# Sixty-four slots a picture: the limit ahead of the weight in every slot, attention's exponentials at the end of the slot before, a new plan around the scan, and a loop over eight pictures

## The chip, the cores and the metric

The kernel runs on one core of a Trainium2 chip. The core has five engines with a program of their own each: TensorE (PE, matrix products), VectorE (DVE), ScalarE (ACT), GpSimd (POOL) and SyncE (SP, which here only issues transfers). They wait for each other by semaphores. What counts is the time of one execution on the device in microseconds.

## The reference, cut to what matters

64 pictures of 64 x 64 pixels and 64 channels are computed, each by itself:

```python
h = tokenizer(x)                      # 256 tokens of 64 numbers a picture, by attention over 4 x 4 pixels
h = h + mamba(layernorm(h))           # a selective scan forward and backward, 16 states, 256 steps
h = h + ffn(layernorm(h))

def ffn(x):                           # 8 heads
    q = (x @ Wq) * DIM ** -0.5
    # product keys: the 16 best of 64 keys twice, then the 16 best of the 16 x 16 sums
    scores, ind = pk(x)               # softmax over the 16
    k = einsum('bnhk,bnhkd->bnhd', scores, keys_table[ind])
    v = einsum('bnhk,bnhkd->bnhd', scores, values_table[ind])
    sim = where(causal, einsum('bihd,bjhd->bhij', q, k), neg)
    out = einsum('bhij,bjhd->bhid', softmax(sim), v)
    return out @ Wo                   # over all heads

def scan(u, delta, A, Bm, Cm, D):     # once forward, once backward
    h = exp(delta * A) * h + delta * u * Bm      # step by step, 128 channels x 16 states
    y = einsum('bdn,bn->bd', h, Cm) + D * u
```

## The kernel before, in words

**Two ways to read the tables.** For four heads ("gathered") GpSimd fetches the 16 chosen rows of each token from memory. For the four "dense" heads the whole table of 4096 rows a head goes past TensorE: 64 **slots** a picture, 16 to a head, 256 table rows each. Of each row and token a slot computes the weight, which is nearly always nothing, and multiplies the table by it.

**A slot s** has these steps, on an even or an odd PSUM bank (`zd_ps[s % 2]`):
- `o`: PE writes a first product of the slot into the bank (`overs`, L1018).
- `l`: ACT makes a limit of it in place (`over_limit`, L1255, a Relu of 128 x 512).
- `z`: PE adds the exponents (`exponents`, L1031). It waits for `l`.
- `w`: ACT takes the exponential, which gives the weights (`weights`, L1262).
- `d`: PE multiplies the table's rows by the weights (`product_part`, L1008, four matmuls).

**A picture** is in work over several periods. A period is 64 rows of a table, one slot in each. Names that begin with `F.` belong to the tokenizer and the scan of a later picture, `S.` to the key search of the next, `g` sums the gathered rows, `a0` to `a7` are the eight heads of causal attention with the stages 0 (queries and values), 3 (scores, and on DVE their maxima), 4 (exponentials on ACT), 5 (transposed, copied) and 6 (times the values, added up on DVE). The digit behind the sign is the picture's lead: `F.sc+2` belongs to the picture two ahead.

**The order of the work** is written out by hand: PE_ORDER, ACT_ORDER, DVE_ORDER and SP_ORDER hold for each engine 64 rows, and an engine runs through them from left to right without ever changing it. A row of PE reads

```text
21 z20+0 o21+0 d19+0 g1.2+0
```

so that slot 21 on PE is `z20`, `o21`, `d19`. ACT's row of that slot was `w20 l21 a0.4`. What PE did can be seen by others only through one semaphore, `slot_step`, which `o` alone counts up:

```python
mm(zd_ps[s % 2][:], pick_b[:, 1, :], moving[r][:], start=True, stop=True,
   skip_group_check=True).then_inc(slot_step, 1)
```

so that a reader of a PE step waits for the first `o` behind it: `w20` and `l21` both wait for `o21`, and the maxima of `a0.3`, which stands at the end of slot 20's row on PE, wait for `o21` too.

**Other names of the prediction.** On ACT, `F.sc` (L1171), `F.xd` (L1190), `F.dt0` and `F.dt1` (up to L1187) are small steps ahead of the scan, and `F.dc0` to `F.dc7` the scan's decays, four exponentials of 128 x 255 each (L1196). On DVE, `F.dl` (L1556 to L1560) makes the scan's step sizes, `F.B0` to `F.B3` its inputs (L1567), `F.sf` and `F.sb` are four scans each forward and backward (L1579), `F.C` multiplies the states (L1588 and L1590); `S.e0` to `S.e7` write one-hot lists (L1804, and L1809 in six of them), which PE's `S.E0` to `S.E3` read (L995), two of them for one `S.E`; `S.R0` to `S.R7` work out the rows that GpSimd fetches (L1709, L1713, and L1719 and L1721 in every other); `S.pr1` (L1665 to L1672) is what `R0` reads. `a2.5` on DVE is the reciprocal of the sums that ACT's exponentials leave (L1831), `a2.6` adds up (L1838).

**The loop.** The first periods and the last are written out; between them each engine runs a loop, with 29 iterations of two periods in it (GpSimd 31).

Of the kernel before, what the change touches and what calls it, by code (L numbers as in the profile page):

```python
# [182 lines left out]
39 w38+0 l39+0 S.cp+1 F.dt0+2
40 w39+0 F.xd+2 l40+0 F.dt1+2
41 w40+0 a2.5+0 l41+0 F.dc0+2
42 w41+0 S.E0+1 l42+0 S.mi1+1
43 w42+0 a3.0+0 l43+0
44 w43+0 l44+0 F.dc1+2
45 w44+0 l45+0 F.dc2+2
46 w45+0 l46+0 a3.4+0  # L190
47 w46+0 l47+0 F.dc3+2
48 w47+0 l48+0 k2+0 F.dc4+2 a3.5+0 K2+0
49 w48+0 l49+0
50 w49+0 l50+0 F.dc5+2 S.E1+1
51 w50+0 l51+0 a4.0+0
52 w51+0 l52+0 S.wg+1
53 w52+0 l53+0 F.dc6+2
54 w53+0 l54+0 F.dc7+2
55 w54+0 a4.4+0 l55+0
56 w55+0 a4.5+0 l56+0  # L200
57 w56+0 l57+0
58 w57+0 l58+0 S.hi2+1
59 w58+0 l59+0 a5.0+0
60 w59+0 l60+0
61 w60+0 l61+0
62 w61+0 l62+0 a5.4+0
63 w62+0 l63+0 S.mi2+1
# [8 lines left out]
5 a6.3-1 S.n0+1 S.n1+1 S.lo3+0 S.R7+0  # L216
6 F.rf+2 a6.5-1
7 a6.6-1 S.T0+1
8 
9   # L220
# [49 lines left out]
59 S.R3+1 a5.3+0  # L270
60 
61 S.wb0+1 S.e5+1 a5.5+0
62 S.R4+1 S.lo2+1 S.R5+1
63 S.wb1+1 S.R6+1
# [116 lines left out]
def build(nc, x, wkvT, lnkv, wqT, lnq, projE, w_inT, w_x, w_xT, w_dtT, b_dt, a_log, d_skip,  # L391
# [4 lines left out]
    with ExitStack() as ctx:  # L396
# [407 lines left out]
        @block.gpsimd  # L804
        def _(pool):
            def gather_image(b, k):
                for u in range(PARTS):
# [17 lines left out]
            with pool.Fori(0, (IMAGES - 2) // 2) as i:  # L825
                gather_image(i * 2 + 1, 1)
                gather_image(i * 2 + 2, 0)
            gather_image(IMAGES - 1, 1)
# [3 lines left out]
        def _(pe):  # L832
# [273 lines left out]
            with pe.Fori(0, (IMAGES - 6) // 2) as i:  # L1106
                period(i * 2 + 3, 1)
                period(i * 2 + 4, 0)
            for b in range(IMAGES - 3, IMAGES + 1):
# [816 lines left out]
```

## Time and profile before

| | before |
|---|---|
| time, median of 3 runs (lowest to highest) | 11875.98 us (11864.46 to 11879.08) |
| the profiled execution | 11876.72 us |
| its span | 11874.9 us |
| mean granted clock of PE | 0.984 of full speed |
| PE busy | 11007.4 us, 93% of the span |
| DVE busy | 10210.0 us, 86% |
| ACT busy | 7850.5 us, 66% |
| POOL busy | 8452.9 us, 71% |

The time is that of the whole execution, and the span lies 1.8 us below it. A busy share is a mean over a period whose parts differ: where the scan stands (slots 40 to 60 or so) DVE is far busier than in the other slots. An engine that has little idle time on the whole can still have it where others wait, and so the rows below go by stretches of one picture. A row of such a stretch gives its start and end, its length, the busy time and the number of instructions of PE, PE's weight loads, DVE, ACT and POOL, then the granted clock of PE as a share of full speed (1.00 is 2.4 GHz, 0.50 is 1.2 GHz), the share of the transfer engines and GB/s.

### The profile page before, as it was taken

Reading aid. Unit: us, or ns where it says so; the run is one execution under the profiler, and the core shown is the slowest. Engines: PE = TensorE matmul, PEld = TensorE weight load, DVE = VectorE, ACT = ScalarE, POOL = GpSimd, SP = SyncE. Lnnn points to the kernel's source line nnn. Section 1 sums busy time; section 2 is a strip of 40 time slices with the busy share of each in tenths; the row PEclk is TensorE's granted clock in tenths of the full one; section 3 lists DMA queues with packets and bytes.
Section 4 is the critical chain, followed back from the end, with each engine's and each line's share of the span. In section 5 each row is a group of like instructions: output and inputs, shape, how many; then the busy total and the mean of one; then the engine's idle time right before and its main releaser. Section 6 shows DMA issues by size and latency. Waiting matters only on the chain.

```text
span 11874.9 us, 263894 instructions
## 1 busy us (share of the span) xinstructions
PE 11007.4 (93%) x70396; PEld 9141.7 (77%) x70396; DVE 10210.0 (86%) x42192; ACT 7850.5 (66%) x17926; POOL 8452.9 (71%) x8196
## 2 busy tenths in 40 slices
PE   3999999999999999999999999999999999999999
PEld 2777777777777777777777777777777777777777
DVE  6889898898898898888988988988988889889883
ACT  2666666666666666666666666666666666666665
POOL 0677777777777777777777777777777777777776
PEclk6999999999999999999999999999999999999999
DMA  2566565565565565665655655656656556556554
GB/s 63 155 175 176 161 175 168 168 178 162 169 181 160 173 177 161 175 172 164 177 166 171 178 160 172 181 158 175 175 163 175 171 166 176 162 171 180 158 169 136
DMA packets 1651836, 1975.58 MB, mean 166 GB/s; under 512 B 336238, under 2 KB 1125870, under 8 KB 1649902
## 3 DMA queue, kind: packets, MB, share of 16 engines
q1 hardware_dynamic: 1387950, 1418.48, 40.8%
q0 software_dynamic: 262144, 537.40, 16.8%
q8 instruction: 663, 10.86, 0.4%
q14 instruction: 1079, 8.84, 0.2%
HBM read 1881.20 MB, written 73.40 MB: 165 GB/s over the span
## 4 chain that ended last, share of the span: by engine, by line
PE 54%; DVE 30%; issue 8%; ACT 5%; DMA 1%; DVEq 1%; POOL 0%; SPq 0%; ACTq 0%; POOLq 0%
PE bank L1008 15%; PE bank L1044 9%; DVE decay L1579 8%; PE bank L1031 6%; PE bank L1018 5%; DVE decay L1588 5%; PE bank L891 4%; ACT bank L1255 3%; DVE onehot L1804 3%; DVE apart L1709 3%; PE bank L972 2%; PE bank L995 2%; DVE decay L1590 2%; DVE row_f L1713 2%; PE bank L1060 2%
## 5 line engine op out<-in xcount | busy, mean ns | idle before, releaser
L819 POOL DMA_INDIRECT gath<-in_table_dram,rowsT x8192 | 8452.7, 1032 | 3394.1 <-issue 2468.8
L1008 PE MATMUL bank<-weight,rowtab 128*128 128x256 f32 x16384 | 4250.9, 381 | 0.0
L1262 ACT ACTIVATE weight<-bank 128x512 f32<-128x512 f32 x4096 | 2440.8, 596 | 2735.7 <-PE bank L1018 2703.2
L1008 PEld LDWEIGHTS bank<-weight,rowtab 128*128 128x128 f32 x16384 | 3109.6, 190 | 762.5 <-issue 20.2
L1255 ACT ACTIVATE bank<-bank,seventeen 128x512 f32<-128x512 f32 x4096 | 2711.1, 662 | 14.7 <-PE bank L1018 11.6
L1044 PEld LDWEIGHTS bank<-spread,gath 128*128 128x128 f32 x16384 | 2157.1, 192 | 148.6 <-issue 15.7
L1044 PE MATMUL bank<-spread,gath 128*128 128x96 f32 x16384 | 2112.5, 272 | 5.7 <-DMA gath<-in_table_dram,rowsT 5.7
L1031 PE MATMUL bank<-moving,pick_b 96*128 96x512 bf16 x4096 | 1580.1, 386 | 468.5 <-ACT bank L1255 399.3
L1018 PE MATMUL bank<-moving,pick_b 96*128 96x512 bf16 x4096 | 1557.7, 380 | 0.0
L1579 DVE TENSOR_TENSOR_SCAN decay<-decay,wide 128x256 f32<-128x256 f32 x2048 | 1238.0, 670 | 3.4
L1031 PEld LDWEIGHTS bank<-moving,pick_b 96*128 96x128 bf16 x4096 | 436.8, 107 | 908.6 <-ACT bank L1255 745.2
L1196 ACT ACTIVATE decay<-delta,a_neg 128x255 f32<-128x255 f32 x2048 | 868.3, 505 | 131.9 <-DVE mx L1560 131.9
L1838 DVE SCALAR_TENSOR_TENSOR acc<-bank,rrow,acc 128x64 f32<-128x64 f32 x1024 | 241.0, 277 | 823.8 <-PE bank L1018 750.5
L1588 DVE TENSOR_TENSOR decay<-decay,wide 128x512 f32<-128x512 f32 x1024 | 660.6, 687 | 17.1 <-DMA wide<-states 14.6
L1804 DVE TENSOR_TENSOR onehot<-keys_b,idx_b 128x1024 bf16<-128x1024 bf16 x1024 | 657.9, 689 | 0.0
L938 PE MATMUL bank<-decay,ident 128*128 128x256 f32 x2048 | 543.9, 394 | 69.5 <-DVE decay L1590 69.5
L891 PEld LDWEIGHTS bank<-wkv,pix 128*128 128x128 f32 x4096 | 523.6, 193 | 100.5 <-issue 90.1
L891 PE MATMUL bank<-wkv,pix 128*128 128x130 f32 x4096 | 553.4, 279 | 5.3 <-ACT pix L1156 3.1
L1709 DVE TENSOR_TENSOR apart<-pair_row,fin_p 128x400 f32<-128x400 f32 x1024 | 540.0, 568 | 4.2
L1713 DVE TENSOR_REDUCE row_f<-apart 128x16 f32<-128x800 f32 x512 | 504.9, 986 | 17.5
L1809 DVE TENSOR_TENSOR onehot<-onehot,count_b 128x1024 bf16<-128x1024 bf16 x768 | 496.9, 688 | 13.3
L1018 PEld LDWEIGHTS bank<-moving,pick_b 96*128 96x128 bf16 x4096 | 403.1, 98 | 85.7 <-issue 2.5
(268 smaller groups left out, 16966.3 us busy)
## 6 DMA issues: line engine op xcount, KB each, us to landing
rowtab<-in_tableD_dram SPq DMA_DIRECT2D x2048, 256.0 KB
wide<-states SPq DMA_DIRECT2D x512, 512.0 KB
moving<-keyspace SPq DMA_DIRECT2D x4096, 64.0 KB
gath<-in_table_dram,rowsT POOLq DMA_INDIRECT x8192
moving<-keyspace SPq DMA_DIRECT2D x4096, 32.0 KB
pix<-in_x_dram SPq DMA_DIRECT2D x504, 256.0 KB
keyspace<-split SPq DMA_DIRECT2D x256, 256.0 KB, 3.4
out_dram<-acc SPq DMA_DIRECT2D x64, 64.0 KB
```

Of the source, the lines that this page charges most:

```text
L819: pool.indirect_dma_start(out=gath[:, u % RING, j, :], out_offset=None, in_=table, in_offset=bass.IndirectOffsetOnAxis(ap=rowsT[k][:, col: ...
L891: last = mm((scan_ps, misc)[c % 2][:, (n - n0) * KVW:(n - n0 + 1) * KVW], pix[:, n * TOK + t * P:n * TOK + (t + 1) * P], wkv[:], start=Tru ...
L1008: mm(dense_ps[:, 0:TOK], rowtab[:, r, s % 2 * 2 + half, :], weight[s % 2][:, half * TOK:(half + 1) * TOK], start=(s % 16 == 0 and half == ...
L1018: mm(zd_ps[s % 2][:], pick_b[:, 1, :], moving[r][:], start=True, stop=True, skip_group_check=True).then_inc(slot_step, 1)
L1031: mm(zd_ps[s % 2][:], pick_b[:, 0, :], moving[s % KEY_RING][:], start=False, stop=True, skip_group_check=True)
L1044: mm(sums_ps[:, col:col + STREAM], gath[:, u % RING, j, :], flat[:, col:col + STREAM], start=True, stop=True)
L1255: af(zd_ps[s % 2][:], zd_ps[s % 2][:], ACT.Relu, scale=-BIG, bias=seventeen[:, 0:1]).then_inc(over_ready, 1)
L1262: ins = af(weight[s % 2][:], zd_ps[s % 2][:], ACT.Exp, scale=-1.0)
L1579: ins = v.tensor_tensor_scan(d[:, one], d[:, one], j[:, one], 0.0, ALU.mult, ALU.add)
L1588: last = v.tensor_tensor(hs[:, n], hs[:, n], quarter[q][:, n], ALU.mult)
L1709: last = v.tensor_tensor(apart[:, r], pair_row[:, u, :].unsqueeze(1).to_broadcast([P, TOPK // 2, PAIRS]), fin_p[:, u, r].unsqueeze(2).to_b ...
L1804: ins = v.tensor_tensor(hot[:, h], keys_b[:], mine[:, h].unsqueeze(1).to_broadcast([P, KEYS, TOPK]), ALU.is_equal)
```

## The change

1. **ACT's pair.** In each row `l` stands ahead of `w`. PE's steps wait accordingly: a new semaphore, `weight_ready`, is counted up by every `w`, and `o` and `d` wait on it; before, both inferred from a limit behind it that the weight was done.
2. **Other ACT items** stand behind the pair and not within it (`F.sc`, `F.xd`, `F.kv2` and others).
3. **Exponentials of attention** (`a0.4`, `a1.4`, `a3.4`, `a4.4`, `a7.4`) move from behind a limit to the end of the row before that, so that they stand ahead of it.
4. **The decays.** Eight items of four exponentials become sixteen of two (`F.dx0` to `F.dx15`), spread over rows 41 to 54.
5. **DVE's plan.** `a2.5` stands ahead of `e0`, `F.dl` ahead of `e1`, `a2.6` ahead of `R0`; `a3.5`, `a3.6` and `a4.3` ahead of scan items of their rows; `R2`, `R3`, `e4` and `e5` move behind the scan; `R4` to `R6` and `wb1` move into rows 6 to 8 of the next period.
6. **The loop** has 7 iterations of eight periods on all engines, and what is left over is written out.

The arithmetic, the transfers, PE's order and SP's order stay. The diff, cut:

```diff
+TURN = 8
+TURNS = (IMAGES - 6) // TURN
...
 ACT_ORDER
-20 w19+0 l20+0
-21 w20+0 l21+0 a0.4+0
+20 l20+0 w19+0 a0.4+0
+21 l21+0 w20+0
...
 DVE_ORDER
-41 S.e1+1
-42 F.dl+2 a2.5+0 S.R0+1 a2.6+0
+41 F.dl+2 S.e1+1
+42 a2.6+0 S.R0+1
...
-                    pe.wait_ge(over_ready, b * SLOTS + s + 2)
+                    pe.wait_ge(weight_ready, b * SLOTS + s + 1)
...
-                wait(pe, over_ready, b * SLOTS + s)
+                wait(pe, weight_ready, b * SLOTS + s - 1)
...
-                if name[:2] == "dc":
-                    q, r = int(name[2]) // 2, int(name[2]) % 2
-                    if name == "dc0":
+                if name[:2] == "dx":
+                    half = int(name[2:])
+                    q, r, n0 = half // 4, half // 2 % 2, half // 4 * 4 + half % 2 * 2
+                    if half == 0:
                         act.wait_ge(delta_ready, a + 1)
-                    for n in range(q * 4, q * 4 + 4):
+                    for n in range(n0, n0 + 2):
...
-                    last.then_inc(decay_ready, 1)
+                    if half % 2 == 1:
+                        last.then_inc(decay_ready, 1)
...
-                ins = af(weight[s % 2][:], zd_ps[s % 2][:], ACT.Exp, scale=-1.0)
-                if isinstance(b, int) and b == IMAGES - 1 and s == SLOTS - 1:
-                    ins.then_inc(over_ready, 1)
+                af(weight[s % 2][:], zd_ps[s % 2][:], ACT.Exp, scale=-1.0).then_inc(weight_ready, 1)
...
-            with act.Fori(0, (IMAGES - 6) // 2) as i:
-                period(i * 2 + 3, 1)
-                period(i * 2 + 4, 0)
+            with act.Fori(0, TURNS) as i:
+                for j in range(TURN):
+                    period(i * TURN + 3 + j, (3 + j) % 2)
                 new_period()
-            for b in range(IMAGES - 3, IMAGES + 1):
+            for b in range(3 + TURNS * TURN, IMAGES + 1):
```

On ACT, from slot 20 to slot 22: `weight` is a slot's `w`, `bank` its `l`, and `prob,rowsum` are the two exponentials of `a0.4`. Before:

```order
L1262 ACTIVATE weight<-bank 128x512
L1255 ACTIVATE bank<-bank,seventeen 128x512
L1259 REGISTER_ALU
L1262 ACTIVATE weight<-bank 128x512
L1255 ACTIVATE bank<-bank,seventeen 128x512
L1292 ISA
L1293 ACTIVATE prob,rowsum<-bank,negmax 128x128
L1294 ACTIVATE prob,rowsum<-bank,negmax 128x256
L1259 REGISTER_ALU
L1262 ACTIVATE weight<-bank 128x512
L1255 ACTIVATE bank<-bank,seventeen 128x512
```

And in the changed kernel:

```order
L1261 ACTIVATE bank<-bank,seventeen 128x512
L1268 ACTIVATE weight<-bank 128x512
L1296 ISA
L1297 ACTIVATE prob,rowsum<-bank,negmax 128x128
L1298 ACTIVATE prob,rowsum<-bank,negmax 128x256
L1260 REGISTER_ALU
L1261 ACTIVATE bank<-bank,seventeen 128x512
L1268 ACTIVATE weight<-bank 128x512
```

The pair is turned round, and the exponentials stand ahead of slot 21's limit, where before they stood behind it.

On ACT, slots 45 and 46, with `decay` for the scan's decays and `prob` for `a3.4`. Before:

```order
L1262 ACTIVATE weight<-bank 128x512
L1255 ACTIVATE bank<-bank,seventeen 128x512
L1196 ACTIVATE decay<-delta,a_neg 128x255 x4
L1259 REGISTER_ALU
L1262 ACTIVATE weight<-bank 128x512
L1255 ACTIVATE bank<-bank,seventeen 128x512
L1292 REGISTER_ALU
L1293 ACTIVATE prob,rowsum<-bank,negmax 128x128
L1294 ACTIVATE prob,rowsum<-bank,negmax 128x256
```

And in the changed kernel:

```order
L1261 ACTIVATE bank<-bank,seventeen 128x512
L1268 ACTIVATE weight<-bank 128x512
L1201 ACTIVATE decay<-delta,a_neg 128x255 x4
L1296 REGISTER_ALU
L1297 ACTIVATE prob,rowsum<-bank,negmax 128x128
L1298 ACTIVATE prob,rowsum<-bank,negmax 128x256
L1260 REGISTER_ALU
L1261 ACTIVATE bank<-bank,seventeen 128x512
L1268 ACTIVATE weight<-bank 128x512
L1201 ACTIVATE decay<-delta,a_neg 128x255 x2
```

The limit of slot 46 now stands behind both exponentials and so behind the maxima that they wait for.

On DVE, slots 40 to 42, from the end of `pr1`: `onehot` is `e1` and then `e2` and `e3`, `delta`, `du` and `mx` are `F.dl`, `rrow` is `a2.5`, `apart` and `row_f` are `R0`, `acc` is `a2.6`. Before:

```order
L1672 TENSOR_TENSOR pair_row<-pair_row,pos 128x400
L1804 TENSOR_TENSOR onehot<-keys_b,idx_b 128x1024 x2
L1809 TENSOR_TENSOR onehot<-onehot,count_b 128x1024 x2
L1556 TENSOR_SCALAR delta<-bank,bdt 128x256
L1557 TENSOR_TENSOR delta<-delta,dlog 128x256
L1558 TENSOR_TENSOR du<-delta,uz 128x256
L1560 COPY mx<-du 128x1
L1830 REGISTER_ALU
L1831 RECIPROCAL rrow<-rowsum 128x2
L1709 TENSOR_TENSOR apart<-pair_row,fin_p 128x400 x2
L1713 TENSOR_REDUCE row_f<-apart 128x16
L1835 REGISTER_ALU
```

And in the changed kernel (the reciprocal stands ahead of `e0` and is not in this piece):

```order
L1676 TENSOR_TENSOR pair_row<-pair_row,pos 128x400
L1560 TENSOR_SCALAR delta<-bank,bdt 128x256
L1561 TENSOR_TENSOR delta<-delta,dlog 128x256
L1562 TENSOR_TENSOR du<-delta,uz 128x256
L1564 COPY mx<-du 128x1
L1808 TENSOR_TENSOR onehot<-keys_b,idx_b 128x1024 x2
L1813 TENSOR_TENSOR onehot<-onehot,count_b 128x1024 x2
L1839 REGISTER_ALU
L1842 SCALAR_TENSOR_TENSOR acc<-bank,rrow,acc 128x64 x2
L1713 TENSOR_TENSOR apart<-pair_row,fin_p 128x400 x2
L1717 TENSOR_REDUCE row_f<-apart 128x16
```

`F.dl` went ahead of `e1`, and `a2.6` ahead of `R0`.

## Rows read from the trace of the kernel before

**Rows 1.** Waits of PE: what waited for what, total us, times, longest.

```profile
PE bank L1031 <- ACT bank L1255: 399.3, 752, 1.0
...
PE bank L1031 <- issue: 62.8, 49, 2.7
```

**Rows 2.** A line of DVE that runs once a picture, its first and last start.

```profile
L1594 DVE TENSOR_TENSOR left<-bank,uz x64: 691/692/694, 157.0 to 11537.8; 128x512 f32<-128x512 f32 x64
```

**Rows 3.** Windows: slots 0–1, 2–38, 47–50, 51–54, 55, and 1 behind an edge.

```profile
3929.70:3936.59 6.89, 5.77 (x37) 4.58 (x36) 5.45 (x10) 5.67 (x10) 5.06 (x6) 1.00 0.39 112
3936.59:4035.45 98.86, 96.22 (x604) 80.35 (x604) 80.57 (x499) 65.67 (x149) 67.17 (x70) 0.98 0.49 141
4059.58:4070.62 11.04, 9.45 (x55) 7.56 (x56) 10.90 (x22) 10.34 (x27) 8.90 (x8) 1.00 0.76 199
4070.62:4079.46 8.84, 7.92 (x49) 6.39 (x48) 8.69 (x15) 7.53 (x19) 6.83 (x7) 1.00 0.96 287
4079.46:4083.60 4.14, 3.58 (x21) 3.02 (x22) 4.14 (x9) 3.39 (x10) 3.41 (x3) 1.00 0.93 240
4114.30:4117.70 3.40, 3.39 (x11) 2.72 (x11) 0.19 (x1) 3.35 (x6) 2.50 (x3) 0.50 0.36 93
```

**Rows 4.** Timeline, slots 21 and 22: start us, us, engine, line, operation.

```profile
3994.32 0.38 PE L1018 MATMUL bank<-moving,pick_b 96*128 96x512 bf16 x1
3995.04 0.41 DVE L1828 TENSOR_REDUCE negmax<-bank 128x1 f32<-128x256 f32 x1
3996.26 0.38 PE L1031 MATMUL bank<-moving,pick_b 96*128 96x512 bf16 x1
3996.95 0.60 ACT L1262 ACTIVATE weight<-bank 128x512 f32<-128x512 f32 x1 [0.18 <-PE bank L1018]
3997.45 0.66 ACT L1255 ACTIVATE bank<-bank,seventeen 128x512 f32<-128x512 f32 x1
3998.16 0.39 PE L1031 MATMUL bank<-moving,pick_b 96*128 96x512 bf16 x1 [0.44 <-ACT bank L1255]
```

**Rows 5.** Timeline, the exponents of slot 24.

```profile
4002.86 0.39 PE L1031 MATMUL bank<-moving,pick_b 96*128 96x512 bf16 x1 [0.74 <-ACT bank L1255]
```

**Rows 6.** Timeline, slots 39 to 47: e0, a2.5, e1, F.dl, E0, R0, to z46.

```profile
4036.85 1.28 DVE L1804 TENSOR_TENSOR onehot<-keys_b,idx_b 128x1024 bf16<-128x1024 bf16 x2
4037.08 0.21 ACT L1294 ACTIVATION_READ_ACCUMULATOR prob<-bank,negmax 128x1 f32 x1
...
4041.29 1.31 DVE L1804 TENSOR_TENSOR onehot<-keys_b,idx_b 128x1024 bf16<-128x1024 bf16 x2
...
4043.85 0.48 DVE L1556 TENSOR_SCALAR delta<-bank,bdt 128x256 f32<-128x256 f32 x1
...
4044.08 2.17 PE L995 MATMUL bank<-ident_b,onehot 128*128 128x128 bf16 x32
...
4045.58 1.06 DVE L1709 TENSOR_TENSOR apart<-pair_row,fin_p 128x400 f32<-128x400 f32 x2
...
4047.96 2.54 DVE L1804 TENSOR_TENSOR onehot<-keys_b,idx_b 128x1024 bf16<-128x1024 bf16 x4
...
4050.42 0.68 DVE L1567 TENSOR_TENSOR wide<-wide,du 128x512 f32<-128x512 f32 x1
...
4056.52 1.07 DVE L1709 TENSOR_TENSOR apart<-pair_row,fin_p 128x400 f32<-128x400 f32 x2
...
4058.74 0.42 DVE L1828 TENSOR_REDUCE negmax<-bank 128x1 f32<-128x256 f32 x1
...
4059.43 0.37 ACT L1293 ACTIVATE prob<-bank,negmax 128x128 f32<-128x128 f32 x1
4059.58 0.39 PE L1031 MATMUL bank<-moving,pick_b 96*128 96x512 bf16 x1 [0.44 <-ACT bank L1255]
...
4060.28 0.60 ACT L1262 ACTIVATE weight<-bank 128x512 f32<-128x512 f32 x1
```

**Rows 7.** Timeline, the first exponents behind the end of a loop iteration.

```profile
4112.39 0.39 PE L1031 MATMUL bank<-moving,pick_b 96*128 96x512 bf16 x1 [1.81 <-issue]
```

More of the change, by code:

```diff
@@ L183 @@
[L183 to L207, printed above, removed]
+0 l0+0 w63-1 k3-1 a5.5-1 F.sq2+2 F.sq3+2 S.E2+0
+1 l1+0 w0+0 K3-1
+2 l2+0 w1+0 S.hi3+0 F.g+1 F.sq0+2
+3 l3+0 w2+0 a6.0-1
+4 l4+0 w3+0 F.sq1+2
+5 l5+0 w4+0 S.n+1 S.mi3+0
+6 l6+0 w5+0 a6.4-1 F.kv0+2
+7 l7+0 w6+0 S.E3+0 F.kv1+2 a6.5-1 F.kv2+2
+8 l8+0 w7+0
+9 l9+0 w8+0 F.kv3+2 S.tb+1 S.s0+1
+10 l10+0 w9+0 F.kv4+2 F.kv5+2
+11 l11+0 w10+0 F.kv6+2 F.kv7+2 S.s1+1 a7.0-1
+12 l12+0 w11+0
+13 l13+0 w12+0 F.kv8+2 S.s2+1 F.kv9+2
@@ new lines @@
+14 l14+0 w13+0 a7.4-1
+15 l15+0 w14+0 F.kv10+2 F.kv11+2
+16 l16+0 w15+0 a7.5-1 F.rs0+2 k0+0
+17 l17+0 w16+0 K0+0
+18 l18+0 w17+0 F.t0+2 S.s3+1 a0.0+0
+19 l19+0 w18+0
+20 l20+0 w19+0 a0.4+0
+21 l21+0 w20+0
+22 l22+0 w21+0
+23 l23+0 w22+0
+24 l24+0 w23+0 F.sc+2
+25 l25+0 w24+0 a0.5+0
+26 l26+0 w25+0
+27 l27+0 w26+0 a1.0+0
+28 l28+0 w27+0
+29 l29+0 w28+0 F.t1+2 a1.4+0
+30 l30+0 w29+0
+31 l31+0 w30+0 F.rs1+2
+32 l32+0 w31+0 k1+0 a1.5+0 K1+0
+33 l33+0 w32+0 S.wd+1
+34 l34+0 w33+0 F.t2+2 S.ln+1 F.ez+2
@@ new lines @@
+35 l35+0 w34+0 S.hi0+1 a2.0+0
+36 l36+0 w35+0 F.sg+2
+37 l37+0 w36+0
+38 l38+0 w37+0 S.mi0+1 S.hi1+1 a2.4+0
+39 l39+0 w38+0 S.cp+1 F.dt0+2
+40 l40+0 w39+0 F.xd+2 F.dt1+2
+41 l41+0 w40+0 a2.5+0 F.dx0+2 F.dx1+2
+42 l42+0 w41+0 S.E0+1 S.mi1+1 F.dx2+2
+43 l43+0 w42+0 a3.0+0 F.dx3+2
+44 l44+0 w43+0 F.dx4+2
+45 l45+0 w44+0 F.dx5+2 F.dx6+2 a3.4+0
+46 l46+0 w45+0 F.dx7+2
+47 l47+0 w46+0 F.dx8+2
+48 l48+0 w47+0 k2+0 a3.5+0 K2+0
+49 l49+0 w48+0 F.dx9+2
+50 l50+0 w49+0 S.E1+1 F.dx10+2
+51 l51+0 w50+0 a4.0+0 F.dx11+2
@@ L208 @@
+52 l52+0 w51+0 S.wg+1 F.dx12+2
+53 l53+0 w52+0 F.dx13+2 F.dx14+2
+54 l54+0 w53+0 F.dx15+2 a4.4+0
+55 l55+0 w54+0
+56 l56+0 w55+0 a4.5+0
+57 l57+0 w56+0
+58 l58+0 w57+0 S.hi2+1
+59 l59+0 w58+0 a5.0+0
+60 l60+0 w59+0
+61 l61+0 w60+0
+62 l62+0 w61+0 a5.4+0
+63 l63+0 w62+0 S.mi2+1
 """
@@ L215 @@
 4
[L216 to L220, printed above, removed]
+5 a6.3-1 S.n0+1 S.n1+1 S.lo3+0
+6 F.rf+2 a6.5-1 S.R4+0
+7 S.R5+0 S.R6+0
+8 S.R7+0 S.wb1+0
+9 a6.6-1 S.T0+1
 10 S.T1+1 S.T2+1 S.T3+1
@@ L239 @@
 28
-29 S.wb3+0 S.L0+1 F.h1+2 S.L1+1
+29 S.L0+1 F.h1+2 S.L1+1
 30 S.L2+1 F.nw1+2 S.L3+1
@@ L250 @@
 39 S.lo0+1 S.i+1 S.re1+1
-40 S.e0+1 S.pr1+1
-41 S.e1+1
-42 F.dl+2 a2.5+0 S.R0+1 a2.6+0
+40 a2.5+0 S.e0+1 S.pr1+1
+41 F.dl+2 S.e1+1
+42 a2.6+0 S.R0+1
 43 S.e2+1 S.e3+1 F.B0+2
@@ L256 @@
 45 S.R1+1 F.sf0+2
-46 S.R2+1 a3.3+0
+46 a3.3+0
 47 F.sb0+2 F.B1+2 S.lo1+1
 48 F.sf1+2
-49 F.sb1+2 a3.5+0
-50 F.B2+2 a3.6+0 S.e4+1
+49 a3.5+0 F.sb1+2
+50 a3.6+0 F.B2+2
 51 F.sf2+2 F.C0+2
 52
-53 F.sb2+2 a4.3+0 F.B3+2
+53 a4.3+0 F.sb2+2 F.B3+2
 54 F.C1+2 F.sf3+2
@@ L269 @@
 58 S.A3+1 F.C3+2
[L270 to L274, printed above, removed]
+59 a5.3+0 S.e4+1
+60 S.e5+1
+61 S.wb0+1 a5.5+0
+62 S.lo2+1 S.R2+1
+63 S.R3+1
 """
@@ L824, in _ @@
             gather_image(0, 0)
[L825 to L828, printed above, removed]
+            with pool.Fori(0, TURNS) as i:
+                for j in range(TURN):
+                    gather_image(i * TURN + 1 + j, (1 + j) % 2)
+            for b in range(1 + TURNS * TURN, IMAGES):
+                gather_image(b, b % 2)
         @block.tensor
@@ L1023, in empty_slot @@
                 if b == IMAGES:
-                    pe.wait_ge(over_ready, IMAGES * SLOTS + (0 if s == 0 else 1))
+                    pe.wait_ge(weight_ready, IMAGES * SLOTS - (1 if s == 0 else 0))
                 mm(zd_ps[s % 2][:, 0:1], ident_b[:], ident_b[:, 0:1], start=True, stop=True,
@@ L1105, in _ @@
                 period(b, b % 2)
[L1106 to L1109, printed above, removed]
+            with pe.Fori(0, TURNS) as i:
+                for j in range(TURN):
+                    period(i * TURN + 3 + j, (3 + j) % 2)
+            for b in range(3 + TURNS * TURN, IMAGES + 1):
                 period(b, b % 2)
@@ L1331, in _ @@
             new_period()
-            with act.Fori(0, (IMAGES - 6) // 2) as i:
-                period(i * 2 + 3, 1)
-                period(i * 2 + 4, 0)
+            with act.Fori(0, TURNS) as i:
+                for j in range(TURN):
+                    period(i * TURN + 3 + j, (3 + j) % 2)
                 new_period()
-            for b in range(IMAGES - 3, IMAGES + 1):
+            for b in range(3 + TURNS * TURN, IMAGES + 1):
                 period(b, b % 2)
@@ L1865, in _ @@
             new_period()
-            with dve.Fori(0, (IMAGES - 6) // 2) as i:
-                period(i * 2 + 3, 1)
-                period(i * 2 + 4, 0)
+            with dve.Fori(0, TURNS) as i:
+                for j in range(TURN):
+                    period(i * TURN + 3 + j, (3 + j) % 2)
                 new_period()
-            for b in range(IMAGES - 3, IMAGES + 1):
+            for b in range(3 + TURNS * TURN, IMAGES + 1):
                 period(b, b % 2)
```

42 lines of the change are left out of this document (3 added, 39 removed).

## The prediction, made before the changed kernel ran

> **What bounds the kernel now.** First the waits of TensorE (PE) [rows 1]: PE is nearly always at work, and what it waits for most is ScalarE (ACT): 752 times for the limit `l` (L1255), 399.3 us. The row "<- issue", 62.8 us in 49 waits, is the end of a loop iteration; 29 of these exist. Then how long a picture takes: one line that runs once per picture first starts at 157.0 and last at 11537.8 us, 63 pictures later [rows 2], which is 180.6 us each. So 1 us per picture is 62 us in the end (I count 62 of 64 pictures as full ones, since the first and the last stand partly in thin periods).
>
> Then one picture cut into stretches by its slots [rows 3]. Length minus PE busy is what a better order can win: slots 0–1 1.12 us, slots 2–38 2.64, slots 47–50 1.59, slots 51–54 .92, slot 55 .56. VectorE (DVE) is busy 10.90 of 11.04, 8.69 of 8.84 and 4.14 of 4.14 us in three of these: in the scan both engines are full, and what is late there is late because DVE got to it late, or because ACT stood in a block of four exponentials. GpSimd and the transfers are in no large wait of PE, and the change keeps all their work.
>
> **The change, part by part.** *1. The loop.* 29 iterations become 7, so 22 edges go. One edge costs 62.8 / 29 = 2.17 us [rows 1]: −48 us. Nothing takes its place, since the periods within an iteration already run into each other without one. The upper bound is this; the lower is half of it, should code that now repeats less often come later. The Trainium skill ("Advanced Engine Details and Errata", section Control Flow Timing) gives some 51 ns for a branch and 108 ns for a compare-and-branch; by that 22 edges would be worth only about 3 us, and the time 45 us higher than I forecast. The row is of this kernel and holds whatever the edge brings beside the branch, so the row decides.
>
> *2. The limit first.* Both of ACT's steps in a slot, `w` of the slot before and `l` of this one, are released by the same `o`. Before, the circle is z to w .69, w to l .50, l to z .71 (3996.26, 3996.95, 3997.45, 3998.16) [rows 4], 1.90 us. Now `l` starts where `w` did, .47 after `o`, `w` follows after about .57 (the pitch behind a limit; the limit is .66 long, the weight .60), and the next `o` waits for `w` and not for `l`: .47 + .57 + .65 = 1.69. Only slots with nothing else in them feel this: 6, 14, 16, 32 and 38, five times .21: −1.05 us. In slot 24 `F.sc` stood between `w` and `l`, and PE waited .74 for it [rows 5]; now it stands behind both: −.5. Slots 10 and 25 carry more on ACT than before: +.2.
>
> *3. Exponentials of attention close the row in front.* `a0.4` stood behind `l21`; now it stands ahead of it. It needs DVE's maxima, which themselves need slot 21's `o`: they end at 3995.04 + .41, 1.13 us behind that `o` (3994.32) [rows 4]. So `l21` can't start until the maxima, the two exponentials (.85) and their hand-over have passed: z21 comes some 2.75 behind o21 rather than 1.94: +.8. `a1.4` ahead of `l30` is the same thing with the maxima earlier: +.4. `a7.4` and `a4.4` have their maxima by then and cost nothing; what would hide them is the rest of the slot's work on PE. All edits of this part together with slots 10 and 25: +1.4.
>
> *4. Slots 39–46.* This is the largest loss. DVE's list now begins with `a2.5`, which needs ACT's second sum (ends 4037.08 + .21 = 4037.29 [rows 6]), so `e0` starts at about 4037.55, not 4036.85. `e0` and `pr1` last 4.44 (to 4041.29); then `F.dl` in 1.53 (4043.85 to 4045.58, less .2 for the reciprocal there), to 43.5; then `e1`, 2.56, to 46.1. PE's `E0` needs it for its second half (half of 2.17): E0 ends at 47.2 rather than 46.1. `a2.6` now stands ahead of `R0` and needs the `o` behind E0 (47.4) and a hand-over of .5: 47.9. From there `R0` and `a2.6` take 2.38 (4045.58 to 4047.96), `e2` and `e3` 2.46 (to 4050.42), B0, R1 and the first scan 6.10 (to 4056.52), and `R2` is gone: 58.85. The maxima of `a3.3` take .6, the start of `a3.4` .27 more, its length .85 (4059.43 to 4060.28): only then, at 60.55, does `l46` start, because `a3.4` now stands ahead of it. z46 follows .71 later, at 61.27, and before it was 4059.58: +1.7 us per picture. Here the waiting instruction has queued behind it `l46`, `w45` and a half of the decays; PE waits for the first.
>
> *5. Slots 47–55.* The decays now come in pairs (.85 us at most in the way, where it was 1.7), `a3.6`, `a4.3` and `a3.5` stand ahead of DVE's scan steps, and `R2` (2.06) and `e4` (2.55) come only after the scan. That takes DVE off PE's back, and more so as PE arrives 1.7 later. Of the 1.59 + .92 + .56 = 3.07 us of idle PE [rows 3] I take 2.8, nearly all, since each of the three kinds of waiting has its cause moved; what I leave is for hand-overs that no order removes. Bounds: 0 and 3.07. What is late next is `R2`, `R3` and `e5` in rows 59–63, which have PE's E2 in row 63 as their reader.
>
> *6. Rows 62–63 and 5–8.* `R4` to `R6` move from rows 62 and 63 into rows 6 to 8 of the next period, so that DVE comes earlier to `F.y`, the first item of the period, for whose sums PE's `F.g` waits in slot 1. In slots 2–38 DVE is idle for 98.86 − 80.57 = 18.3 us [rows 3], so the moved items find room there. Of PE's 1.12 idle in slots 0–1 (bounds 0 and 1.12) I take .9. GpSimd's last gathers get their rows later, but it's not waited for.
>
> Sum: −1.05 − .5 − 2.8 − .9 + 1.4 + 1.7 = −2.15 us per picture, times 62: −133. With the loop −48. The profiled execution took 11876.7 us (the median of the runs is .7 lower, no difference): 11876.7 − 133 − 48 = 11695.
>
> **Rivals.** *A. The maxima come in time.* If `a2.6` and `e1` don't delay DVE, `a3.4` in slot 46 holds nothing, and slots 39–46 gain .4 from the `xd` that is out of the limit's way: −5.25 + 1.4 − .4 = −4.25 per picture: 11876.7 − 264 − 48 = 11565. For it: DVE gets there without `R2`, 2.06 earlier. Against it: E0's second half has e1 as its only source, and e1 is now behind F.dl.
>
> *B. The scan doesn't give back.* DVE stays at 99% there, so moving its items only moves who is late; slots 47–55 gain 1.0 instead of 2.8. Then −.35 per picture: 11807.
>
> *C. The clock.* In one stretch behind a loop edge, the last of [rows 3], the granted clock is 0.50, that is 1.2 GHz, and shortly before it PE had been idle for 1.81 us [rows 7]. The hold of `l46` leaves PE idle for over 1 us in every picture. Work of 3.39 us at half clock would have been 1.7 at full, so this is 1.7 per picture at most, 105 us: 11800. Against it: slots 47–50 hold 1.59 us of idle time in pieces at a clock of 1.00, and 22 edges of that kind go. [...]
>
> *D. Slower.* ACT serves slots in order, so each us that `a3.3`'s maxima come later than I reckon is a us of PE in every picture. The gain, 181 us, is used up if they come 2.9 us later (181 / 62). For it: DVE has 22 us of work (4036.85 to 4059.16) in front of them, with three new waits (`a2.5`, `a2.6`, F.dl) whose late release isn't made up. Against it: I have already put each of these waits in. At 4 us: 11945.
>
> **How the numbers follow.** A measurement tells .2% or 24 us from nothing. Forecast (11640 to 11755): 45%. A: 19%. B: 12%. C: 8%. Everything cancels, within .2%: 5%. D: 11%. Faster is the sum of the first four, .84. The range 11535 to 11830 holds the forecast, C, nearly all of A (its lower edge is A with slots 47–55 giving all of their 3.07, 11548, and a little below it) and B with half of the loop's gain (11807 + 24), and leaves out D and the rest.
>
> **What would show it.** Part 1: PE's issue row at some 15 us. Part 2: limits' row [rows 1] far lower, slot 6 at 1.69. Part 3: z21 2.75 behind o21, the limit's releaser there the exponentials or the maxima. Part 4: E0 in two halves with a wait on `e1`, and a wait of over 1 us on the limit of slot 46. Part 5: slots 47–55 with under 1 us of idle PE. I'm wrong if slot 46 waits 3 us and more, if the granted clock falls to 1.2 GHz once per picture, or if the edges' time stays.

## The result, and the profile after

The changed kernel takes 11908.08 us (median of 11 runs, 11889.06 to 11930.12), the kernel before on the same chip 11871.77: 1.0031 of it, interval 1.0022 to 1.0041. I had forecast 11695, so the change is slower by .3% where I expected 1.5% less.

PE's waits in the changed kernel (what waited for what, total us, times, longest):

```profile
PE bank L1035 <- ACT bank L1261: 178.7, 246, 1.8
PE bank L1064 <- DVE acc L1842: 137.7, 68, 2.8
PE bank L1022 <- ACT weight L1268: 96.5, 452, 0.2
PE bank L999 <- DVE onehot L1813: 78.6, 66, 4.0
...
PE bank L1035 <- issue: 14.4, 11, 2.3
```

In the kernel before, two of these rows read:

```profile
PE bank L1060 <- DVE acc L1838: 95.9, 186, 0.7
...
PE bank L995 <- DVE onehot L1809: 6.4, 3, 3.4
```

Against [rows 1] the two rows at which the change aims did what it says: waits for the limit fell from 399.3 to 178.7 us, the loop's edges from 62.8 to 14.4. Three rows have grown or are new. `acc` is `a5.0` in slot 58 waiting for DVE's `a4.6`: 137.7 us where it was 95.9, and 2.8 us at the longest where it was .7. `onehot` is E0 waiting for `e1` in slot 41. The 96.5 us for `weight` are new: `o` now waits for the weight, so a part of the limits' gain came back there. And the page's first row shows something that no wait shows:

```profile
PE 11107.0 (93%) x70396; PEld 9136.4 (77%) x70396; DVE 10253.1 (86%) x42192; ACT 7857.3 (66%) x17926; POOL 8389.8 (70%) x8196
```

PE ran the same 70396 matmuls, and they took 11107.0 us where they took 11007.4. The clock is a third of that: 299.3 us of the busy time lie in stretches at a granted clock of 0.50, where it was 236.1, and half of the difference, an estimate of what it costs, is 32.

Where the time went shows best by stretch. From one start of the exponents' line to the next is a slot; this is the mean over pictures 3 to 59 of the two traces, worked out from those starts, as are all slot times below:

| us a picture | before | after | difference | forecast |
|---|---|---|---|---|
| slots 63 to 2 (loop edge, `F.y`) | 16.34 | 13.95 | −2.4 | −1.7 |
| slots 3–38 (pair, a0.4, a1.4) | 95.18 | 95.53 | +.35 | −.15 |
| slots 39–46 (E0, the hold) | 24.14 | 25.71 | +1.6 | +1.7 |
| slots 47–55 | 24.12 | 22.94 | −1.2 | −2.8 |
| slots 56–62 | 21.31 | 23.44 | +2.1 | 0 |
| sum | 181.10 | 181.58 | +.5 | −2.9 |

The first three lines together came to −.5 where −.15 was forecast, which is near. The scan (the last two together) was to give 2.8 and took .95: 3.75 us a picture, 230 us in 62 pictures, and the whole miss is 213.

In picture 30 of the changed kernel, the timeline of slots 41 to 47 shows what the third line is made of (start us, us, engine, line, operation):

```profile
5872.67 1.29 DVE L1808 TENSOR_TENSOR onehot<-keys_b,idx_b 128x1024 bf16<-128x1024 bf16 x2
...
5875.35 1.22 PE L999 MATMUL bank<-ident_b,onehot 128*128 128x128 bf16 x16 [1.10 <-DVE onehot L1813]
...
5877.05 0.48 DVE L1842 SCALAR_TENSOR_TENSOR acc<-bank,rrow,acc 128x64 f32<-128x64 f32 x2 [1.75 <-PE bank L1022]
...
5888.17 0.41 DVE L1832 TENSOR_REDUCE negmax<-bank 128x1 f32<-128x256 f32 x1
5888.62 0.37 ACT L1297 ACTIVATE prob<-bank,negmax 128x128 f32<-128x128 f32 x1 [2.26 <-DVE negmax L1832]
...
5889.42 0.66 ACT L1261 ACTIVATE bank<-bank,seventeen 128x512 f32<-128x512 f32 x1
...
5890.14 0.39 PE L1035 MATMUL bank<-moving,pick_b 96*128 96x512 bf16 x1 [1.67 <-ACT bank L1261]
```

Read from top to bottom it is the chain of my step 4: `e1` late, so E0's second half waits 1.10; `a2.6`, now ahead of `R0`, waits 1.75 for the `o` behind E0; the maxima of `a3.3` come at 5888.17, ACT has stood 2.26 for them, and `l46` starts only behind the exponentials. PE is idle 1.67: this is called the hold below. What follows in the same picture, first slot 47 and a part of it, then slots 55 to 57, and slot 58 (length, then busy PE, PEld, DVE, ACT, POOL, the granted clock, DMA share, GB/s):

```profile
5890.14:5894.22 4.08, 3.87 (x17) 3.34 (x18) 4.08 (x9) 3.10 (x7) 3.17 (x4) 0.69 0.30 82
5891.70:5895.10 3.40, 3.40 (x16) 2.89 (x15) 3.40 (x8) 1.53 (x4) 2.48 (x4) 0.50 0.50 140
5909.81:5919.44 9.63, 9.41 (x56) 7.91 (x56) 9.56 (x17) 5.84 (x14) 7.49 (x8) 1.00 0.92 237
5919.44:5924.80 5.36, 3.49 (x19) 2.70 (x18) 5.33 (x13) 1.17 (x2) 4.45 (x4) 1.00 0.80 268
```

Behind the hold the granted clock is 0.50 (1.2 GHz) for 3.40 us: slot 47 takes 4.08 us, and 2.87 in pictures where the clock stays. In the trace it is so in 37 of the 57 pictures in slot 47, and in 17 in slot 58. The kernel before had its half clock in slots 0 to 2, in 38 stretches: 28 in pictures that begin behind a loop edge, and 10 in pictures that don't.

And the scan's end in that picture, timeline:

```profile
5899.25 0.83 SPq L772 DMA_DIRECT2D wide<-states  x2
...
5899.92 0.48 DVE L1842 SCALAR_TENSOR_TENSOR acc<-bank,rrow,acc 128x64 f32<-128x64 f32 x2 [2.66 <-PE bank L1022]
...
5905.57 1.29 DVE L1592 TENSOR_TENSOR decay<-decay,wide 128x512 f32<-128x512 f32 x2 [1.43 <-DMA wide<-states]
...
5922.17 0.45 DVE L1842 SCALAR_TENSOR_TENSOR acc<-bank,rrow,acc 128x64 f32<-128x64 f32 x2
...
5922.77 0.67 PE L1064 MATMUL bank<-xT,wq_ffn 128*128 128x256 f32 x2 [1.87 <-DVE acc L1842]
```

SP issues two of the states' loads once DVE's second backward scan step (`sb1`) is done and its own list has come to them; the second of the two, .45 us behind the first, is the one that DVE's first product with the states (`C0`) waits for. Ahead of that DVE waits 2.66 us for PE at `a3.6`. From C0 to `a4.6` DVE works 16.6 us (5905.57 to 5922.17) in a row, and PE's `a5.0` in slot 58 waits for that. Over the whole trace the products with the states wait like this (line, what it waited for, us, times), first in the kernel before, then in the changed one:

```profile
L1588 DVE TENSOR_TENSOR decay<-decay,wide x1024: 660/685/749, 128.9 to 11523.2; 128x512 f32<-128x512 f32 x171
...
  DMA wide<-states: 14.6, 18
```

```profile
L1592 DVE TENSOR_TENSOR decay<-decay,wide x1024: 665/685/748, 127.8 to 11553.2; 128x512 f32<-128x512 f32 x171
...
  DMA wide<-states: 120.2, 65
```

### The profile page after: what moved, and what is told of

Same layout as the page of the kernel before. It is cut to its first block and busy times, and to the rows that moved or that the text cites. A ratio compares the mean times of both kernels' runs of the same rounds, so it can differ in the third digit from the quotient of the medians.

```text
span 11902.4 us, 261202 instructions
## 1 busy us (share of the span) xinstructions
PE 11107.0 (93%) x70396; PEld 9136.4 (77%) x70396; DVE 10253.1 (86%) x42192; ACT 7857.3 (66%) x17926; POOL 8389.8 (70%) x8196
## 5 line engine op out<-in xcount | busy, mean ns | idle before, releaser
L1012 PEld LDWEIGHTS bank<-weight,rowtab 128*128 128x128 f32 x16384 | 3070.4, 190 | 822.5 <-ACT weight L1268 106.6
L1048 PE MATMUL bank<-spread,gath 128*128 128x96 f32 x16384 | 2141.7, 274 | 7.4 <-DMA gath<-in_table_dram,rowsT 7.3
L1035 PE MATMUL bank<-moving,pick_b 96*128 96x512 bf16 x4096 | 1577.3, 385 | 200.0 <-ACT bank L1261 178.7
L1022 PE MATMUL bank<-moving,pick_b 96*128 96x512 bf16 x4096 | 1554.3, 379 | 105.1 <-ACT weight L1268 96.5
L1201 ACT ACTIVATE decay<-delta,a_neg 128x255 f32<-128x255 f32 x2048 | 916.2, 521 | 33.1 <-DVE mx L1564 33.1
```

The lines of the kernel that those rows point to most:

```text
L1012: mm(dense_ps[:, 0:TOK], rowtab[:, r, s % 2 * 2 + half, :], weight[s % 2][:, half * TOK:(half + 1) * TOK], start=(s % 16 == 0 and half == ...
L1035: mm(zd_ps[s % 2][:], pick_b[:, 0, :], moving[s % KEY_RING][:], start=False, stop=True, skip_group_check=True)
L1048: mm(sums_ps[:, col:col + STREAM], gath[:, u % RING, j, :], flat[:, col:col + STREAM], start=True, stop=True)
```

## The experiments

Three theories. P: the hold of slot 46, through the half clock and late loads, is what costs. Q: `R2` and `e4` had filled DVE's wait for the states, so moving them behind the scan gave nothing, and slot 58 stays late whatever else is done. N: nothing done in slot 46 is worth anything. All runs below are timed against the kernel before on the same chip.

**The loop alone**, on the kernel before:

```diff
-            with act.Fori(0, (IMAGES - 6) // 2) as i:
+            with act.Fori(0, TURNS) as i:
+                for j in range(TURN):
+                    period(i * TURN + 3 + j, (3 + j) % 2)
```

> The kernel before with the loop of eight periods alone. By the issue row of the kernel before (62.8 us in 29 iterations) 22 edges are 48 us: 11815 to 11835, issue row at 15 us. If the edge's idle time also throws the clock down, another 20 us: 11800. If PE's time behind an edge is only made up by shorter waits afterwards: 11860 to 11875.

11811.65 us, .9949 (.9932 to .9966): 60 us less. The issue row is 14.9 us where it was 62.8:

```profile
PE bank L1034 <- issue: 14.9, 18, 2.3
```

So 48 of the 60 us are the row's, as forecast; the other 12 aren't in it. The clock can account for them: in pictures 3 to 59 the time at 0.50 fell from 136.5 to 105.8 us, and half of the difference is 15. But 27 of the 38 stretches at half clock in slots 0 to 2 are left, with seven edges, so most of them aren't the edges' doing. By the Trainium skill's figures for branches ("Advanced Engine Details and Errata", section Control Flow Timing), 22 edges would have been worth an estimated 3 us; the measurement decides, an edge of this kernel costs 2 to 3 us.

**a3.4 behind the pair of slot 46**, on the changed kernel:

```diff
-45 l45+0 w44+0 F.dx5+2 F.dx6+2 a3.4+0
-46 l46+0 w45+0 F.dx7+2
+45 l45+0 w44+0 F.dx5+2 F.dx6+2
+46 l46+0 w45+0 a3.4+0 F.dx7+2
```

> The changed kernel with a3.4 back behind the pair of slot 46, nothing else. Theory P (the hold of slot 46's limit leaves PE idle 1.67 us, throws the granted clock to 0.50 behind it, and PE, now late, delays SP's loads of the states, for which DVE then waits, so that slot 58 waits too): slot 46 back at 1.7 to 1.9 us, almost no half clock in slot 47, the wait for DVE's acc in slot 58 down from 2.8 to under 1 us; 2.5 to 3.5 us a picture, 11690 to 11760. Theory Q (R2 and e4 were what filled DVE's wait for the states, so slot 58 is late whatever slot 46 does): only slot 46 and the clock come back, slot 58 keeps its 2 us, 11780 to 11830. Theory N (what slot 46 gives is taken back in the next slots by DVE): 11890 to 11910.

11828.6 us, .9962 (.9948 to .9976), 79 less than the change. Slot 46 went from 3.13 to 1.35 us, slot 47 from 3.79 to 2.87, the half clock there from 37 pictures to none. But slot 58 went up from 6.02 to 6.41, with half clock in 31 pictures. The time is Q's.

**DVE's rows 40 to 42 as before**, on the changed kernel:

```diff
-40 a2.5+0 S.e0+1 S.pr1+1
-41 F.dl+2 S.e1+1
-42 a2.6+0 S.R0+1
+40 S.e0+1 S.pr1+1
+41 S.e1+1
+42 F.dl+2 a2.5+0 S.R0+1 a2.6+0
```

> The changed kernel with DVE's rows 40 to 42 as they were (e1 ahead of F.dl, a2.5 and a2.6 behind e1, a2.6 behind R0). Theory P: PE's E0 doesn't wait for e1 any more (1.1 us less), the maxima of a3.3 come 2 us earlier because R2 is no longer ahead of them, so the hold in slot 46 and the half clock go as well; ACT waits some 2 us for F.dl in slot 41 as it did before. 3 to 4 us a picture, 11660 to 11730. Theory Q: slot 58's wait stays at 2 to 2.8 us, 11760 to 11840.

11797.76 us, .9937 (.992 to .9953). E0's wait fell from 78.6 to 7.6 us and the hold went, although a3.4 still stands ahead of the limit: the maxima now come in time. Slots 39–46 take 23.59 us (25.71 in the change, 23.94 in the run before). Slots 39–62 together take 72.09 us in the change, 70.51 in the run before and 70.52 here. So both edits gave 1.6 us a picture, but PE, here .8 us earlier than in the run before by the end of slot 55, lost these .8 again in slots 56–62. (The profiled execution of the run before was 21 us below its median and this one 6 us above; by the medians the two are 31 us, .5 us a picture, apart.) Slot 58 is 6.89. PE's and DVE's waits there:

```profile
PE bank L1064 <- DVE acc L1842: 218.4, 130, 2.8
```

```profile
  DMA wide<-states: 175.3, 65
```

P falls as the whole account with this, but not in part. These are the times of C0's load behind the start of slot 41 (medians; a load has landed when its semaphore counts up for the last time, and where DVE waits for it, C0 starts .02 us later):

| | issued | landed | C0 starts |
|---|---|---|---|
| kernel before | 27.1 | 32.7 | 33.1 |
| the change | 29.9 | 35.7 | 35.7 |
| a3.4 behind the pair | 28.0 | 33.4 | 33.4 |
| DVE's rows 40 to 42 as before | 26.3 | 33.25 | 33.3 |

With a3.4 moved, the load was issued 1.9 us earlier than in the change and landed 2.3 earlier: the hold did delay it, as P says. With DVE's rows it was issued another 1.7 earlier and landed at nearly the same time, so there something other than its issue sets the landing.

**E1 behind the hold**, on the changed kernel:

```diff
-45 z44+0 o45+0 d43+0 g2.6+0 S.E1+1
-46 z45+0 o46+0 d44+0
+45 z44+0 o45+0 d43+0 g2.6+0
+46 z45+0 o46+0 d44+0 S.E1+1
```

> The changed kernel with PE's E1 (2.15 us) moved from the end of slot 45 to the end of slot 46, ahead of the exponents that are held. a3.4 still holds the limit. Theory P: PE has work during the hold, no idle over .3 us there, no half clock in slot 47; slots 45 to 47 together 2 to 2.5 us shorter, slot 58's wait smaller by 1 to 2: 11700 to 11790. If the clock falls for another reason than that idle time, the half clock stays in slot 47 and only 1.2 us a picture come back: 11830.

11918.25 us, 1.004 (1.0026 to 1.0055): nothing. Slots 45 and 46 take 2.16 + 5.12 us, in the change 4.16 + 3.13, the same sum, and PE is idle as long:

```profile
5877.75 0.39 PE L1035 MATMUL bank<-moving,pick_b 96*128 96x512 bf16 x1 [1.67 <-ACT bank L1261]
```

Both expectations were wrong: E1 stood ahead of that wait already, and moving work about ahead of a wait whose end another engine sets changes nothing. The half clock stayed too, in 43 pictures.

**R2 and e4 back into the wait**, on the kernel with DVE's rows 40 to 42 as before:

```diff
-49 a3.5+0 F.sb1+2
-50 a3.6+0 F.B2+2
+49 a3.5+0 F.sb1+2 S.R2+1
+50 a3.6+0 F.B2+2 S.e4+1
...
-59 a5.3+0 S.e4+1
+59 a5.3+0
...
-62 S.lo2+1 S.R2+1
+62 S.lo2+1
```

> The changed kernel with DVE's rows 40 to 42 as before, and R2 back ahead of a3.6 and e4 back behind B2, where DVE now waits for PE and for the states. Theory T (DVE waits there anyway, so these 4.6 us fill a wait and cost nothing, and moving them behind the scan gave nothing): DVE's wait for the states from 120 to under 30 us in all, slot 58 the same within .3 us, 11785 to 11810. Theory D (DVE's own work sets the end of the scan): 2 to 4 us a picture more by slot 58, 11920 and above. If what they leave behind the scan is of use (R3 and e5 earlier, E2 in slot 63 earlier): up to 1 us less a picture, 11740.

11824.83 us, .9963 (.9949 to .9977). DVE's wait for the states fell from 175.3 to 10.8 us in all, and C0 starts at 33.7 instead of 33.3, though 4.6 us of work were put ahead of it (the load landed at 33.3 in both). The time lies 15 us above the range that theory T of the expectation gave. The 27 us that it costs, .42 a picture, come in slot 50, 2.92 instead of 2.29, where `R2` now stands ahead of `a3.6`. Q holds: this work had filled a wait.

```profile
  DMA wide<-states: 10.8, 18
```

**Three loads of pixels out of the scan**, on the same kernel, in SP's order:

```diff
+21 m27+0 x1+3
+25 m31+0 x2+3
+29 m35+0 x3+3
...
-37 m43+0 x1+3
-48 m54+0 t26+0 x2+3 bq3+2
-54 m60+0 x3+3 t29+0
```

> The changed kernel with DVE's rows 40 to 42 as before, and in SP's order three loads of the next picture's pixels (x1, x2, x3, 256 KB each) out of rows 37, 48 and 54 into rows 21, 25 and 29. With DVE's rows alone the time was 11797.8 and slot 58 still 6.9 us, because DVE's first product with the states waits until some 33.2 us behind slot 41 whenever the load was issued. Theory T (the transfer engines are full from 24 to 41 us behind slot 41, so the load lands when the bytes ahead of it are through): 256 KB fewer ahead of it are some .5 to .9 us, slot 58 that much shorter, half clock in slot 58 rarer: 11735 to 11770. Theory L (a load takes its 6 to 7 us however full the engines are): nothing, 11790 to 11805.

11684.64 us, .9845 (.9825 to .9865), 113 less. C0 starts at 31.9 instead of 33.3 with its load issued at the same 26.3, slot 58 takes 5.60 instead of 6.89, and the half clock there falls from 37 to 13 pictures:

```profile
  DMA wide<-states: 89.9, 64
```

From its issue to its landing the transfer engines took up 2.13 MB in 7.0 us with the loads of pixels in the scan, and 1.60 MB in 5.5 us without. So the load lands when the bytes in its way are through. Theory T holds, and gives more than I put on it.

**The same edit elsewhere.** On the kernel before:

> The kernel before with only the three loads of pixels moved out of the scan. Theory T (R2 and e4 filled the wait for the states in the kernel before, so the load wasn't what DVE waited for there): its wait for the states was .22 us a picture on the mean, at most 14 us in all: 11855 to 11875. If the full transfer engines slowed the kernel before as well, through the states or the keys: .8 to 1.3 us a picture, 11790 to 11820.

11865.69 us, .9995 (.9985 to 1.0004), nothing: there DVE had `R2` and `e4` to do while the load was under way, and C0 starts at 33.1 as before. And on the changed kernel as it is:

> The changed kernel with only the three loads of pixels moved out of the scan; slot 46's hold and its half clock stay. There DVE's product with the states came 6.3 us behind the load's issue, later than in the other runs, and the issue itself was late. If the load still lands later for the bytes ahead of it: .6 to 1.3 us a picture in slot 58, 11825 to 11870. If the load's own time is what is left of the wait: 11895 to 11910.

11858.61 us, .9991 (.9981 to 1.0), 49 less than the change. Slots 56–62 fell from 23.44 to 22.77; the hold and its half clock (39 pictures) are as they were.

**The five exponentials behind the pair**, on the kernel with DVE's rows 40 to 42 as before:

```diff
-14 l14+0 w13+0 a7.4-1
-20 l20+0 w19+0 a0.4+0
-29 l29+0 w28+0 F.t1+2 a1.4+0
...
+21 l21+0 w20+0 a0.4+0
+30 l30+0 w29+0 a1.4+0
+46 l46+0 w45+0 a3.4+0 F.dx7+2
+55 l55+0 w54+0 a4.4+0
```

> The changed kernel with DVE's rows 40 to 42 as before, and all five exponentials (a0.4, a1.4, a3.4, a4.4, a7.4) behind the next row's pair, where they stood before the change. By my step 3 a0.4 costs .7 us in slot 21 and a1.4 up to .4 in slot 30: 11797.8 less .7 to 1.1 us a picture, 11730 to 11755. If the slots behind (22 to 24, each limited by its own exponentials) take it back, 11780 to 11800. a4.4 in slot 55 may cost up to .8 there, which the wait of slot 58 swallows.

11696.48 us, .9854 (.9838 to .9871), 101 less, more than I gave it. Slots 3–38 take 94.72 instead of 95.54 (slot 21 2.16 instead of 2.87, slot 22 .4 less, slots 30 and 31 together .6 less, against +.56 in slot 15 for a7.4 and +.33 in slot 34), which is what was expected. The other .85 is in slots 47–62: C0 is where it was (33.25), but slots 58 and 59 take 10.0 instead of 11.35 us, with half clock in 17 pictures instead of 37. Slots 47–55 took .6 more, and so PE came to slot 58 later and waited less; the .85 is about what the clock gave back, since the time at 0.50 in slots 58–62 fell from 153.6 to 58.0 us in 57 pictures. (Only `a0.4`, `a1.4` and `a3.4` go back to where they were: in the kernel before, `a7.4` and `a4.4` stood within the pair and ahead of the limit.)

**All of DVE's order as before**, on the changed kernel:

> The changed kernel with all of DVE's order as before the change. If DVE's plan is what lost the time (theory T, with R2 and e4 as filling): slots 47 to 59 are as in the kernel before or better, and loop (60 us) and pair (1.1 us a picture up to slot 40) stay: 11740 to 11770. But R2 is ahead of a3.3's maxima again and a3.4 still ahead of the limit, so if that hold (1.2 us and the half clock behind it, 1.3) isn't swallowed by slot 58: 11820 to 11900. R4 to R6 stand in rows 62 and 63 again: up to .6 us in slots 63 to 2.

11950.03 us, 1.0069 (1.0048 to 1.0089), slower than the change. Slots 56–62 are as before (21.40), so DVE's new plan is what made them long. But the hold is back with `R2` ahead of the maxima (slot 46 3.14 us, half clock in slot 47 in 33 pictures), and slot 55 takes 5.70 instead of 3.83. Slots 39–62 are still .6 us shorter than in the change (71.51, 72.09). What makes this run slower stands in slots 63 to 2, 15.01 instead of 13.95: DVE has `R4` to `R6` ahead of `F.y` again.

**The same with the exponentials behind:**

> The changed kernel with all of DVE's order as before the change and the five exponentials behind the next row's pair, so that what is left of the change is the pair (limit first), the decays in halves, the items behind the pair, and the loop. Against the run with DVE's order alone (11950) slots 21 to 31 give .8 and the hold of slot 46 with its half clock 2.5 us a picture. If slot 58 doesn't swallow the latter: 11950 less 3.3 times 62, 11745 plus or minus 25. If the scan's end is fixed by DVE as in the kernel before: what stands before slot 40 and behind slot 59 remains, 11760 to 11800.

11794.82 us, .9932 (.9916 to .9949): 155 less than the run before, 2.5 us a picture for where five pairs of exponentials stand. What is left of the change here is the pair, the halved decays and the loop. The loop alone gave 60 of these 78 us, and the other 18 are less than the 24 that I tell from nothing. As in the kernel before, DVE sets the end of the scan (slots 47–62 46.0 us, before 45.4).

This run differs from the one at 11696.48 us (exponentials behind the pair, DVE's rows 40 to 42 as before) in nothing but the rest of DVE's plan. Slots 47–62 take 46.02 us with the old plan and 46.07 with the new one: part 5 gives nothing. Slots 63 to 2 take 15.32 and 13.97: part 6 gives 1.35 (.9 forecast).

**Together**, on the changed kernel: DVE's rows 40 to 42, the exponentials, the loads of pixels:

> The changed kernel with three things of the earlier runs together: DVE's rows 40 to 42 as before, the five exponentials behind the next row's pair, the loads of pixels out of the scan. If slots up to 40 gain .8 as in the run with the exponentials alone, and the scan 2.2 as in the run with the loads alone: 177.77 less .8, 176.9 us a picture, 11625 to 11645. If DVE's product with the states comes no earlier once PE is earlier, so that the .8 is swallowed in slot 58: 11680.

11627.89 us, .9792 (.9775 to .9808): faster than both kernels, by 245 and 280 us. It isn't quite the sum of its parts (113 and 101 less than 11797.8 would be 11584), since both had taken half clock out of slot 58, which is left in 9 pictures. (Half of what the time at 0.50 in slots 58–62 fell by is 53 us with the loads moved, 48 with the exponentials moved, and 60 with both; the sum counts 41 us twice, and 44 are missing.) PE's waits:

```profile
PE bank L1064 <- DVE acc L1842: 127.0, 130, 2.7
...
PE bank L1077 <- ACT prob L1298: 53.1, 128, 1.6
PE bank L1035 <- ACT bank L1261: 42.9, 124, 0.8
...
PE bank L1035 <- issue: 13.6, 7, 2.4
```

## Why the prediction was wrong

**Parts 1 and 6, the loop and the start of the period: right, and too small.** −1.7 forecast, −2.4 measured in slots 63 to 2; the loop alone gave 60 us for my 48. Some 1.1 of the 2.4 is the clock, which the forecast didn't have: in pictures 3 to 59 the time at 0.50 in slots 63 to 3 fell from 129.7 to 3.4 us. With the loop and DVE's old order it is still 116.0, so most of that came with DVE's new plan.

**Part 2, the pair: right in its mechanism, wrong in what it gives.** Slot 6 took 1.69 us as worked out. Slots 14, 16, 32 and 38 fell to 1.35–1.52 and slot 24 by .85, further than that, but the slots behind them grew by .16 to .52, and slots 3–38 took .35 where .15 was to be won. A part of that is PE's own busy time: with the time at 0.50 counted half it is 10885 to 10889 us in the three traces with the weight first, and 10943 to 11001 in the eleven with the limit first. So 54 us and more, about 1 a picture, came with ACT's new order, and the forecast put them at nothing. The cause is open; no run turns the pair alone.

**Part 3, exponentials ahead of the limit: right.** a0.4 cost .7 in slot 21 (.8 forecast), a1.4 some .6 in slots 30 and 31 (.4). That `a7.4` would "cost nothing" held where it stands now: behind the pair it costs .56 in slot 15.

**Part 4, slots 39–46: right.** +1.7 forecast, +1.6 measured, by the chain as written; the run with DVE's rows 40 to 42 as before takes both E0's wait and the hold away.

**Part 5 is the step that failed.** It said that `R2` and `e4` behind the scan "takes DVE off PE's back" and gave 2.8 us in slots 47–55. Slots 47–55 gave 1.2 and slot 58 took 2.1. I read DVE's 98% busy as DVE being the bound, which it was in the kernel before (idle .39 us a picture in slots 47–55), and counted each microsecond taken out of it. The runs showed in its place: C0 can't start before the states have landed, in the changed kernel 35.7 us behind the start of slot 41, nor `a3.6` before PE has done its step, and these 4.6 us of work had filled that time. Taken out, they left waits: DVE is idle for 4.12 us a picture in slots 47–55 of the changed kernel. Put back, they cost only .4 us a picture. From C0 to `a4.6` there are 16.6 us of DVE without a gap, in both kernels, and slot 58, for which the forecast had no term, is bound to their end. So the time at which the states land carries over to slot 58. The hold made it 2.3 us later, which either of two edits brought back; what PE won beyond that, slot 58 took back. My rival B ("moving its items only moves who is late") named this, with 12% and too small a price, since it took slot 58 to stay as it was.

**The clock is the second part.** Rival C had 8% and was priced 1.7 us a picture at most: it came, in 37 of 57 pictures behind the hold, and there slot 47 takes 1.4 us and slot 48 .2 us longer on the mean; a3.4's move alone took all of it away there. Against the kernel before it weighs less, since the change also took the half clock out of slots 63 to 3: in pictures 3 to 59 the time at 0.50 rose from 136.5 to 194.5 us, some 29 us lost. The Trainium skill ("TensorE: Matmul & The Clock Gate", section Why this matters for your kernels) warns of idle gaps between bursts that are longer than this one. Here 1.67 us stood ahead of the 0.50, so the measurement decides. I had treated the clock as an alternative to the forecast, when my own step 4 made the idle time behind which it fell.

What stays open: why the clock falls behind the hold in 37 pictures and not in the other 20, whose waits are as long. The three loads of pixels were moved together; by their issue times `x2` is the one that delays the states, 5 us ahead of C0's load, while `x1` goes 35 us ahead of it and `x3` mostly when it has landed, but no run moved `x2` alone. Nor did a run try C0's load ahead of the other one in SP's row 50 (`lq1 lq0`): it needs only the first backward scan step, and stands behind a load of 512 KB that needs the second.

## What to carry to other kernels

Work on a busy engine may be the filling of a wait: before moving it away, ask what that engine would then wait for next, here a transfer whose landing other bytes set, and PE. A full engine in a stretch with a full transfer queue isn't proof that the engine is the bound; an edit that takes work out of it and an edit that takes bytes out of the queue tell the two apart. Put nothing that waits for a slow partner ahead of the step that the busiest engine waits for, and follow a gain to the next point where two engines meet.
